# A gather, scatter-add and expert mixture: table rows as two fp32r parts, chunk sums as three passes

### What does this kernel compute?

```python
h = elu(batchnorm(layernorm(x))) @ W.T + b          # node table; only its first 12,500 rows are gathered as a rule
x = x + segment_sum(edge_weight[:, None] * h[src], dst)
t = layernorm(x)
w = softmax(mean(t[None], axis=0) @ Wr + br)        # one gate per node and expert
h = relu(bn(einsum('bfd,edh->bfeh', t[None], W1) + b1))
h = relu(bn(einsum('bfeh,ehk->bfek', h, W2) + b2))
y = einsum('bfeh,ehd->bfed', h, Wo) + bo
return x + einsum('bfed,fe->bfd', y, w)
```

### What does the change do?

A table row is stored as two fp32r parts, the rounded value and the remainder, 2 KB in place of 1 KB. ScalarE makes the first part and VectorE the second; in exchange the clamp of the table stage's activation is folded into its last operation. The mask is built in two parts too, by one operation of 256 elements on VectorE, and a chunk's sum is three fp32r passes (high by high, high by low, low by high) in place of one fp32 product. The rings are 10 rows, 5 masks, 4 ahead. The blocks of cells are dealt 38 to the norm stage, 36 to the table stage and 24 to the last stage, where one is begun every 32 chunks from chunk 144 on.

```diff
 def stage_table(nc, T, extra):
+                    def rows_high(j, par, g):
+                        act.wait_ge(bank_read[par], 2 * (turn + 1))
+                        wait_turns(act, stored[par], 16 * turn)
+                        act.copy(parts[0:np, par, 0:nt, 0, :], rows[0:np, par, 0:nt, :]).then_inc(rows_hi[par], 1)
...
-                        dve.tensor_scalar(pos[:, par, :, 0:w], pos[:, par, :, 0:w], 0.0, -1.0, ALU.max, ALU.add) \
-                            .then_inc(pos_step[par], 1)
...
-                        dve.tensor_tensor(xe[:, par, :, 0:w], neg[:, par, :, 0:w], pos[:, par, :, 0:w], ALU.add) \
+                        dve.scalar_tensor_tensor(out=xe[:, par, :, 0:w], in0=neg[:, par, :, 0:w], scalar=-1.0,
+                                                 in1=given[:, par, :, 0:w], op0=ALU.add, op1=ALU.max) \
                             .then_inc(elu_ready[par], 1)
...
+                    def rows_low(j, par, g):
+                        dve.wait_ge(rows_hi[par], turn + 1)
+                        dve.tensor_tensor(parts[0:np, par, 0:nt, 1, :], rows[0:np, par, 0:nt, :],
+                                          parts[0:np, par, 0:nt, 0, :].bitcast(F32), ALU.subtract).then_inc(rows_lo[par], 1)
 def stage_fused(nc, T):
-    NROWS, NHOT, LEAD = 16, 8, 5
+    NROWS, NHOT, LEAD = 10, 5, 4
...
-        row = S.sb("row", [P, NROWS, D])
-        hot = S.sb("hot", [P, NHOT, P])
+        row = S.sb("row", [P, NROWS, 2, D], F32R)
+        hot = S.sb("hot", [P, NHOT, 2, P], F32R)
...
+        FIRST_CELL, CELL_EVERY, CLEAR_LAG = 2 * CHUNKS * TG, 32, 48
+        turn_at = {FIRST_CELL + CELL_EVERY * i: i for i in range(cell_turns)}
+        clear_at = {FIRST_CELL + CELL_EVERY * i + CLEAR_LAG: i for i in range(len(T.cells_by_stage[2]))}
+        first_late = T.cells_by_stage[2][0] // TG
...
         def gpsimd(pool):
             for n in range(every):
                 g, c = of_chunk(n)
+                if n in turn_at:
+                    cell_turn(pool, turn_at[n])
...
-                pe.matmul(acc[:, :], hot[:, n % NHOT, :], row[:, n % NROWS, :],
-                          start=(c % CHUNKS == 0), stop=(c % CHUNKS == CHUNKS - 1)).then_inc(added, 1)
+                for a, b in ((0, 0), (0, 1), (1, 0)):
+                    last = pe.matmul(acc[:, :], hot[:, n % NHOT, a, :], row[:, n % NROWS, b, :],
+                                     start=(c % CHUNKS == 0 and a == b), stop=(c % CHUNKS == CHUNKS - 1 and a == 1))
+                last.then_inc(added, 1)
...
-                    dve.tensor_scalar(hot[:, n % NHOT, :], T.cols[:, :], rel[:, g % 2, c:c + 1], edge[:, g % 2, c, 1:2],
-                                      ALU.is_equal, ALU.mult).then_inc(hot_ready, 1)
+                    dve.scalar_tensor_tensor(out=hot[:, n % NHOT, :, :],
+                                             in0=T.cols[:, :].rearrange("p (h s) -> p h s", h=1).to_broadcast([P, 2, P]),
+                                             scalar=rel[:, g % 2, c:c + 1],
+                                             in1=wgt[:, g % 2, c, :].rearrange("p (h s) -> p h s", s=1).to_broadcast([P, 2, P]),
+                                             op0=ALU.is_equal, op1=ALU.mult).then_inc(hot_ready, 1)
...
-    T.table = nc.dram_tensor("node_table", [BANDS * T.N, D], F32, kind="Internal").ap()
+    T.table = nc.dram_tensor("node_table", [BANDS * T.N, 2 * D], F32, kind="Internal").ap()
...
+        T.cells_by_stage = range(0, 38), range(38, 74), range(74, T.WINDOWS)
```

More of the change, by code:

```diff
@@ L613, in cell_programs @@
     NB, LAG = 8, 5
+    n = len(windows)
     run = S.sb(tag + "cell_run", [ER, NB, RUN, RECORD])
@@ L616, in cell_programs, with turn @@
     cleared = S.sem(tag + "cell_cleared")
[L618 to L632, removed]
+    def turn(pool, i):
+        if i < n:
+            wait_turns(pool, moved[i % NB], 16 * (i // NB))
+            pool.indirect_dma_start(run[:, i % NB, :, :].rearrange("p r e -> p (r e)"), None, T.sorted,
+                                    bass.IndirectOffsetOnAxis(ap=T.cell_from[:, windows[i]:windows[i] + 1], axis=0)) \
+                .then_inc(brought[i % NB], 16)
+        if i >= LAG:
+            o = i - LAG
+            pool.wait_ge(cleared, o + 1)
+            pool.indirect_dma_start(T.lists, bass.IndirectOffsetOnAxis(ap=T.cell_to[:, windows[o]:windows[o] + 1], axis=0),
+                                    run[:, o % NB, :, :].rearrange("p r e -> p (r e)"), None) \
+                .then_inc(moved[o % NB], 16)
     def clear(dve, i):
@@ L638, in clear, with clear_share, wait_moved @@
                                  op0=ALU.is_lt, op1=ALU.mult).then_inc(cleared, 1)
-    def vector(dve, step):
-        for i in range(2 * step, min(2 * step + 2, len(windows))):
+    def clear_share(dve, step, steps):
+        for i in range(n * step // steps, n * (step + 1) // steps):
             clear(dve, i)
[L644 to L648, removed]
+    def wait_moved(eng):
+        for b in range(min(n, NB)):
+            eng.wait_ge(moved[b], 16 * len(range(b, n, NB)))
+    return n + LAG, turn, clear, clear_share, wait_moved
 def stage_norm(nc, T):
@@ L671, in stage_norm @@
         step, col_std_ready = S.sem("bn_step"), S.sem("bn_std_ready")
-        cell_gpsimd, cell_vector, cell_vector_rest = cell_programs(nc, T, S, "n_", range(0, T.WINDOWS // 2))
+        cell_turns, cell_turn, _, clear_share, wait_moved = cell_programs(nc, T, S, "n_", T.cells_by_stage[0])
         with nc.Block() as block:
@@ L696, in _ @@
             def _(pool):
-                cell_gpsimd(pool)
+                for i in range(cell_turns):
+                    cell_turn(pool, i)
+                wait_moved(pool)
             @block.vector
@@ L730, in _ @@
                 written_out(T.NG, NB, (0, measure), (1, normalise), (2, measure_columns),
-                            beside=lambda s: cell_vector(dve, s))
+                            beside=lambda s: clear_share(dve, s, T.NG + 2))
                 dve.wait_ge(step, 1)
@@ L748, in _ @@
                 dve.wait_ge(step, 8)
-                cell_vector_rest(dve, T.NG + 2)
             @block.tensor
@@ L791, in stage_table @@
     with Stage(nc) as S:
-        pos = S.sb(tag + "elu_pos", [P, 2, KD, GROUP])
+        given = S.sb(tag + "elu_in", [P, 2, KD, GROUP])
         neg = S.sb(tag + "elu_neg", [P, 2, KD, GROUP])
@@ L795, in stage_table @@
         rows = S.sb(tag + "table_rows", [P, 2, TG, D])
+        parts = S.sb(tag + "table_parts", [P, 2, TG, 2, D], F32R)
         ps = S.ps(tag + "ps_table", [P, 4, GROUP])
-        neg_ready, pos_step, exp_ready, elu_ready, products, bank_read, stored = [
-            S.sems(tag + n, 2) for n in ("neg_ready", "pos_step", "exp_ready", "elu_ready", "products", "bank_read",
-                                         "rows_stored")]
+        neg_ready, given_ready, exp_ready, elu_ready, products, bank_read, rows_hi, rows_lo, stored = [
+            S.sems(tag + n, 2) for n in ("neg_ready", "given_ready", "exp_ready", "elu_ready", "products", "bank_read",
+                                         "rows_hi", "rows_lo", "rows_stored")]
         if not extra:
-            cell_gpsimd, cell_vector, cell_vector_rest = cell_programs(nc, T, S, "t_", range(T.WINDOWS // 2, T.WINDOWS))
+            cell_turns, cell_turn, _, clear_share, wait_moved = cell_programs(nc, T, S, "t_", T.cells_by_stage[1])
         def bands(eng, run):
@@ L831, in exponential @@
                             .then_inc(exp_ready[par], 1)
-                    in_turns(act, T.NG, 2, (0, exponential))
+                    def rows_high(j, par, g):
+                        turn = before[par] + j
+                        nt, np = T.tiles(g)
+                        act.wait_ge(bank_read[par], 2 * (turn + 1))
+                        wait_turns(act, stored[par], 16 * turn)
+                        act.copy(parts[0:np, par, 0:nt, 0, :], rows[0:np, par, 0:nt, :]).then_inc(rows_hi[par], 1)
+                    in_turns(act, T.NG, 2, (0, exponential), (2, rows_high))
                 bands(act, run)
@@ L844, in combine @@
                         for k in range(KD):
-                            last = dve.tensor_scalar(pos[:, par, k, 0:w], T.xt[:, k, cols], T.bn_scale[:, k:k + 1],
+                            last = dve.tensor_scalar(given[:, par, k, 0:w], T.xt[:, k, cols], T.bn_scale[:, k:k + 1],
                                                      T.bn_shift[:, k:k + 1], ALU.mult, ALU.add)
-                        last.then_inc(pos_step[par], 1)
-                        dve.wait_ge(pos_step[par], 2 * turn + 1)
-                        dve.tensor_scalar(pos[:, par, :, 0:w], pos[:, par, :, 0:w], 0.0, -1.0, ALU.max, ALU.add) \
-                            .then_inc(pos_step[par], 1)
-                        dve.wait_ge(pos_step[par], 2 * turn + 2)
+                        last.then_inc(given_ready[par], 1)
+                        dve.wait_ge(given_ready[par], turn + 1)
                         dve.wait_ge(exp_ready[par], turn + 1)
```

(71 more changed lines are left out.)

### What does the profiler show before the change?

The page is one execution under the profiler, slowest core; times in us unless marked ns, Lnnn a source line. Parts: engine busy times, 40 slices in busy tenths (PEclk is TensorE's granted clock), DMA queues, the critical chain, the costliest instruction groups (busy, mean ns, idle before and its releaser), DMA issues.

```text
span 3357.4 us, 44161 instructions
## 1 busy us (share of the span) xinstructions
PE 2766.1 (82%) x14531; PEld 2367.4 (71%) x14531; DVE 2164.2 (64%) x5436; ACT 1551.3 (46%) x2181; POOL 1982.3 (59%) x1978
## 2 busy tenths in 40 slices
PE   0000236647899999999999999999999999999999
PEld 0000225423688888888888888888888888888888
DVE  7999787633466665666665666656666566666555
ACT  4544234310344544445544444544454544544466
POOL 0000677757776666667666666666666666676600
PEclk9999999866899999999999999999999999999999
DMA  5000553354343333333333333333333333343300
GB/s 193 0 0 19 180 173 95 106 171 119 110 119 102 102 112 109 108 109 95 109 109 109 110 95 109 110 111 109 94 108 113 109 110 100 100 113 107 99 7 10
DMA packets 229710, 341.18 MB, mean 102 GB/s; under 512 B 116229, under 2 KB 161153, under 8 KB 229364
## 3 DMA queue, kind: packets, MB, share of 16 engines
q0 software_dynamic: 94080, 239.39, 24.6%
q1 hardware_dynamic: 135409, 98.97, 10.1%
HBM read 281.98 MB, written 56.02 MB: 101 GB/s over the span
## 4 chain that ended last, share of the span: by engine, by line
PE 75%; DMA 2%; POOL 1%; issue 1%; DVE 0%; ACT 0%; SPq 0%; ACTq 0%; DVEq 0%
PE z L1220 33%; PE acc L1229 22%; PE o L1220 17%; DMA row<-node_table,idx 2%; POOL row L1211 1%; PE tr L1264 1%; PE misc L1252 1%; PE misc L1264 1%; PE tr L1242 1%; PE misc L1250 1%; PE misc L1258 0%; DVE hot L1396 0%; DMA listed<-window_lists 0%; DVE agg L1407 0%; ACT h_hi L1355 0%
## 5 line engine op out<-in xcount | busy, mean ns | idle before, releaser
L1211 POOL DMA_INDIRECT row<-node_table,idx x1764 | 1727.8, 979 | 792.6 <-PE acc L1229 424.3
L1229 PE MATMUL acc<-row,hot 128*128 128x256 f32 x3528 | 983.3, 393 | 84.8 <-DMA row<-node_table,idx 41.5
L1487 DVE TENSOR_TENSOR h_lo<-act_f,h_hi 128x512 fp32r<-128x512 f32 (+1 forms) x800 | 545.5, 682 | 770.0 <-ACT h_hi L1355 769.9
L1354 ACT ACTIVATE act_f<-z,vec_cols 128x512 f32<-128x512 f32 (+1 forms) x800 | 615.8, 770 | 866.5 <-PE z L1220 866.5
L1229 PEld LDWEIGHTS acc<-row,hot 128*128 128x128 f32 x3528 | 661.1, 195 | 231.5 <-DVE hot L1396 75.5
L1355 ACT ACTIVATE h_hi<-z,vec_cols 128x512 fp32r<-128x512 f32 (+1 forms) x800 | 610.4, 763 | 0.0
L1396 DVE TENSOR_SCALAR hot<-cols,rel,edge 128x128 f32<-128x128 f32 x1764 | 546.7, 342 | 62.3 <-PE acc L1229 61.5
L1220 PE MATMUL o<-wo_hi,h_hi 128*128 128x256 f32 x1568 | 506.6, 323 | 0.9 <-DVE y L1499 0.8
L1220 PE MATMUL o<-wo_lo,h_hi 128*128 128x256 f32 x1568 | 442.9, 282 | 0.0
L1220 PE MATMUL o<-wo_hi,h_lo 128*128 128x256 f32 x1568 | 442.1, 282 | 0.0
L1499 DVE SCALAR_TENSOR_TENSOR y<-o,gate,y 128x256 f32<-128x256 f32 x784 | 341.1, 477 | 99.5 <-PE o L1220 93.3
(11 more groups left out here) (177 smaller groups left out, 2900.7 us busy)
## 6 DMA issues: line engine op xcount, KB each, us to landing
row<-node_table,idx POOLq DMA_INDIRECT x1764, 2.8
ln_x<-in_x_dram SPq DMA_DIRECT2D x24, 512.0 KB, 4.9
node_base<-ln_x SPq DMA_DIRECT2D x24, 512.0 KB, 5.7
node_table<-table_rows SPq DMA_DIRECT2D x24, 512.0 KB, 3.0
agg<-node_base SPq DMA_DIRECT2D x24, 512.0 KB, 4.9
out_dram<-y SPq DMA_DIRECT2D x24, 512.0 KB, 3.2
window_lists<-zeros SPq DMA_DIRECT2D x23, 512.0 KB
listed<-window_lists SPq DMA_DIRECT2D x98, 108.0 KB, 3.5
```

What stands on the lines that cost most here:

```text
L1211: pool.indirect_dma_start(row[:, n % NROWS, :], None, T.table[0:T.N, :], bass.IndirectOffsetOnAxis(ap=idx[:, g % 2, c:c + 1], axis=0)) \
L1229: pe.matmul(acc[:, :], hot[:, n % NHOT, :], row[:, n % NROWS, :], start=(c % CHUNKS == 0), stop=(c % CHUNKS == CHUNKS - 1)).then_inc(added, 1)
L1354: act.activation(act_f[:, b, 0:w], z[b][:, 0:w], ACT.Relu, bias=shift, scale=col)
L1487: dve.tensor_tensor(h_lo[layer - 1][:, e % 2, m, 0:w], act_f[:, n % NZ, 0:w], h_hi[layer - 1][:, e % 2, m, 0:w].bitcast(F32), ALU.subtract) \
```

### How long did it take before?

| | before |
|---|---|
| median of 3 runs | 3365.18 us (3357.68 to 3366.14) |
| profiled execution: its time, its span | 3359.21 us, 3357.4 us |
| TensorE products / weight loads, busy share of the span | 82% / 71% |
| VectorE / ScalarE / GpSimd, busy share of the span | 64% / 46% / 59% |
| gathers: count, median time to landing | 1764, 2.8 us |
| mean traffic | 102 GB/s |

### What did the forecast say?

TensorE was taken as the limit beside the experts. From 3365 us, 108 for cheaper sums and 20 for the first early stage came off, 20 for slower gathers and new waits went on: about 3257, said as 3250, range 3195 to 3310.

### Faster or slower?

Change in run time: -2.3%.

The kernel after takes 3286.24 us (median of 4 runs, 3280.43 to 3293.41) against 3364.28 us (3357.68 to 3366.14): a ratio of 0.9772, 95% interval 0.9749 to 0.9796, 78 us less.

A forecast was written before the change was run, and what follows sets the result against it.

The forecast's parts named there:

- the faster sums: Chunk sums beside the experts: three fp32r passes replace one fp32 product, 1620 chunks at 0.067 us each, 108 us less.
- the table stage: Second early stage: loses 13 blocks but gains VectorE, ScalarE and store work; nothing counted.
- the last 7 us: Total: the terms gave about 3257 us, but the prediction said 3250.
- The price of the passes: Chunk sums on TensorE: one fp32 product 0.43 us, one fp32r pass 0.121 us, three passes 0.36 us.
- the forecast of 108: Chunk sums beside the experts: 1620 chunks, 0.067 us less each, give back 108 us.
- all of it lies on the path: Beside the experts: the 108 us from cheaper chunk sums all shorten the kernel, TensorE being the limit.
- 10 us for this and other new waits: Beside the experts: VectorE rising from 62% to about 75% and shallower rings add 10 us of waits.
- the norm stage: First early stage: 11 fewer blocks at 3.0 us, 33 us at most, counted as 20 us less.
- the mask operation: VectorE's new operation on 256 elements: 0.48 us against 0.34 before.
- the doubled bytes: Transfers beside the experts: busy 0.37 before, they stay below their limit even doubled.
- the chunks ahead of the experts: The 144 chunks before the experts, paced by gathers: 2 KB rows cost an estimated 10 us.
- The rival of the prediction: Beside the experts: two-part mask takes 0.9 us, VectorE paces groups, TensorE waits, about 3420 us; chance of slower 0.07.

### Why was the prediction right, and where its steps were not?

The prediction was 3250 us with 3195 to 3310; measured were 3286.24. The direction and the range held. That the range held is in part luck, because two of the steps missed in opposite directions: the faster sums gave much less beside the experts than was counted, and the table stage gave 27.5 us that were not counted. Without the second the time would have been some 3314 us, outside the range. The terms themselves add up to 3257; no reason was given for the last 7 us.

**The main cause of the measured gain**, by the place where it lies, is the earlier end of the two stages ahead of the gathers, by 43.5 us of the 66 between the two traces. It comes from the 24 blocks of cells (blocks of sorted edges that GpSimd moves into the windows' lists) that left these stages: with the cells alone moved the gathers began 52 us earlier and the kernel took 3311.65 us against 3363 to 3364, and with everything of the change but this move they began 4 us later than before. The experts' 21 groups between the first and the last full store, where nearly all of the gain was forecast, gave only 27 us. The two halves do not add: all but the move of the cells is worth 62 to 64 us by itself, the move 51 to 53, and both 78, because beside the experts the moved cells take back 38 of the 65 us that the faster sums give there without them.

**The price of the passes was right.** The prediction put a chunk sum at 0.43 us before and three passes at 0.36 us. The chains show 0.86 us for two chunks before and 0.34 to 0.36 us for one after that is ready in time. Where nothing else holds TensorE back, with the cells in the early stages and masks built 6 chunks ahead, a group takes 98.6 us against 103.5: 103 us over 21 groups, where the forecast of 108 for 22.5 groups of chunks comes to 101.

**That all of it lies on the path was the step that failed.** The prediction took the faster sums for a gain in time because TensorE was the limit. It asked of VectorE whether it comes next, and of GpSimd it did not ask. Two things took the gain back, 38 us each.

- *GpSimd's issues.* Each gather holds GpSimd for 1.05 us (0.98 before) with 0.3 us to the next one, so the 72 gathers of a group are 97 us before a single cell is moved. The 24 blocks add 48 issues of 1.2 us, with their gaps some 5.6 us to each of 13 groups: 102.8 us, and such a group took 103.4. In the stretch with cells GpSimd has no gap longer than the 0.3 us between issues, and TensorE waits for late rows. With the cells put back into the early stages these waits are gone and the 21 groups took 2109.0 us against 2147.1, 38 us less. VectorE's clearing of the blocks, which moved along, is 24 operations of 0.29 us, 7 us in all. With a third of the passes taken away, an estimated 194 us of TensorE's work, the kernel became only 52 us shorter, for GpSimd was then without a longer gap in every group.
- *The look-ahead of the masks.* The change has 5 masks and builds 4 ahead. The prediction allowed 10 us for this and other new waits. With the cells in the early stages, going to 7 masks and 6 ahead shortened the 21 groups from 2109.0 to 2071.0 us, 38 us, and the kernel from 3300.62 to 3266.17. VectorE's longer operation is part of it, for building only half the mask, with 5 masks and 4 ahead, made the kernel 22 us shorter; but with enough look-ahead its length is hidden.

So 103 us of gain for TensorE, less 38 for the look-ahead and 38 for GpSimd, is the 27 that was measured. These are steps in one order: what the look-ahead costs while cells are moved was not measured.

**The table stage was the other miss.** The prediction counted nothing there, since 13 blocks left but a subtraction on VectorE, a copy and twice the bytes came. Measured were 27.5 us less. Before, GpSimd's issues with their gaps filled the stage (32.7 us of 40, and 25 gaps of 0.3 us), so each block less was time; after, VectorE fills it (39.7 us of 40). With the cells alone moved the stage took 36.3 us less, and with the added work but no block moved away 5.9 us more; the prediction set the one against the other and took them for equal.

**Right in size:** the norm stage (16 us, forecast 20) and the mask operation (0.479 us, forecast 0.48). That the doubled bytes would not matter beside the experts is shown too: with gathers of 1 KB the kernel took 3288.17 us, the same as with 2 KB.

**Right in size, but not for its reason:** the chunks ahead of the experts. The prediction allowed 10 us there for rows of 2 KB, a price that no run shows; the stretch grew by 8.0 us, from 189.4 to 197.4. With gathers of 1 KB it was still 194.4 us. With the cells in the early stages and rows of 2 KB it was 196.0 us, and 191.3 when only half the mask was built. GpSimd goes there from gather to gather, and what grew is the time of a gather on GpSimd: 0.97 us before, 1.02 after, 0.98 with half the mask. So some 5 of the 8 us come with VectorE's new mask operation and 3 at most with the bytes, as far as one trace of each can tell.

The rival of the prediction, a mask operation of 0.9 us that lets VectorE pace the groups, did not come about: VectorE was busy for 357 to 368 of 500 us. Its time of 3420 us does not follow from the rows: VectorE's 64.4 us a group with 72 x 0.56 us more are 105 us, against groups of 103.5, hence some 3390. Yet VectorE mattered in a smaller way, through the look-ahead.

The Trainium skill, "Perfetto Trace Analysis", section "Identifying the Most-Contended Engine", calls matmul busy time a poor measure of how close a kernel is to TensorE's limit, and names the busy share of the weight loads as one of two to use instead. The traces agree: with the cells put back, going from 4 masks ahead to 6 shortened a group by 1.8%; TensorE's busy time in 500 us rose by 1.1%, from 494.7 to 500.0, and that of its weight loads by 1.7%, from 446.9 to 454.3.

Left open is what the change as it stands would take with more masks. It was not tried; GpSimd would still be full in the groups with cells, and even without cells, with 7 masks and 6 ahead, it has only some 2 of 500 us left beyond the gaps between its issues.

### What carries over to other kernels?

Before a gain on the limiting engine is counted in full, add up the next engine's work per round with the gaps between its instructions: GpSimd was 68% busy beside the experts before, and yet its 72 issues of 0.98 us with 0.3 us behind each were already 92 us of a group of 103.5. Work that is moved beside another stage is free only as long as that stage stays slower than the mover; here the cells cost nothing beside fp32 sums and 38 us beside the faster ones, so two changes that were worth 62 to 64 and 51 to 53 us alone brought 78 together. A shallower ring shows up where the consumer becomes faster, and not as idle time of a whole engine: look for short waits in the chain of the faster kernel.

### What did the runs show of the hardware?

A gather's time on GpSimd is not its bytes: 1.05 us for rows of 2 KB and of 1 KB alike. But it is not constant. From 1300 to 2000 us of the kernel after, of the gathers that the timeline shows singly 327 took under 1.0 us and 81 over 1.2 us, and 67 of the 81 began while VectorE's subtraction for h_lo ran, which reads two tensors from SBUF; of the 327 only 14 did. In the kernel before, 20 of 21 long ones did. The timeline of the kernel after shows two of them:

```profile
2700.53 0.69 DVE L1529 TENSOR_TENSOR h_lo<-act_f,h_hi 128x512 fp32r<-128x512 f32 x1 [0.62 <-ACT h_hi L1387]
2700.67 1.38 POOL L1241 DMA_INDIRECT row<-node_table,idx  x1 [0.30 <-issue]
...
2702.27 0.69 DVE L1529 TENSOR_TENSOR h_lo<-act_f,h_hi 128x512 fp32r<-128x512 f32 x1 [0.65 <-ACT h_hi L1387]
2702.35 1.43 POOL L1241 DMA_INDIRECT row<-node_table,idx  x1 [0.30 <-issue]
...
2704.09 0.95 POOL L1241 DMA_INDIRECT row<-node_table,idx  x1 [0.30 <-issue]
2704.37 0.69 DVE L1529 TENSOR_TENSOR h_lo<-act_f,h_hi 128x512 fp32r<-128x512 f32 x1 [0.61 <-ACT h_hi L1387]
```

The gather that began 0.28 us ahead of the subtraction took 0.95 us. For the subtraction this is a reading of the traces; no run took it away. For the new mask operation, which reads two tensors from SBUF as well, a run did. From 1060 to 3000 us of the kernel after, the 250 gathers that began while it ran took 1.05 us in the mean, and 1.08 with the cells put back; when half the mask was built, by the old operation with one tensor, those beside it took 0.96 us, as in the kernel before. That operation is also shorter, so the run does not single out the second tensor. But the 223 gathers that began while VectorE added to y, which takes as long as the new mask (0.48 us) and reads one tensor from SBUF and one from PSUM, took 0.95 us, as did those that began while VectorE stood idle. Most of the growth of a gather beside the experts, from 0.98 to 1.05 us in the mean, lies with the subtraction: 354 of 1364 gathers began in it and took 1.26 us, against 272 of 1349 and 1.09 before. Why they grew was not tested. The Trainium skill, "SBUF — State Buffer", section "Who interferes with whom", says that a VectorE instruction with two inputs in SBUF contends with a GpSimd instruction that reads SBUF, and that the order of issue decides which of the two is blocked. A gather reads its indices from SBUF, and by that rule the trace agrees.

TensorE's granted clock in the chunks ahead of the experts is lower after the change. Engines of the kernel before in that stage (the last three numbers are clock, DMA share, GB/s):

```profile
690.00:879.00 189.00, 130.14 (x323) 75.05 (x324) 75.30 (x201) 17.38 (x19) 143.86 (x149) 0.70 0.50 143
```

And of the kernel after:

```profile
646.00:844.00 198.00, 130.70 (x469) 104.20 (x470) 97.03 (x213) 17.40 (x19) 152.36 (x149) 0.55 0.79 234
```

A mean of 0.55 means that it ran at the lower of its two levels, 1.2 GHz, for most of that stage, with gaps of its own in both kernels; in the experts' stretches it is at or near 1.00 in both. Why it fell further was not tested.
